# Casting in whole pairs, thinner border writes and a new instruction order in a four-layer attention and convolution kernel

## The diff under test

- `cast(j)` issues its four quarters at once, and its halves go round three slots of two PSUM banks (banks 0-1, 2-3, 5-6) in place of two, so `cast(j)` waits only for the first half of pair j-1. Other PSUM users move to make room: the second residual accumulator to bank 7, the variances to banks 6 and 5 by turns.
- The border writes cover only the border: for keys and for values one strip of top and bottom rows and one of the sides, over all pairs, issued ahead of the group norm's powers.
- POOL sums neighbours in two steps, each released by the DVE product that it needs; the seventh neighbour always goes to PE (`out_single` for all four pairs), and `out_sums` comes in two parts.
- The lists of steps of PE, DVE and ACT are reordered, in layers 0 and 1 too (the value projection of layer 0 now precedes the first scores); `conv_weights` moves behind the feed-forward's relus.

```diff
-        quad = ctx.enter_context(nc.psum_tensor("quad", [128, 4, 512], F32))
-        low = [ctx.enter_context(nc.psum_tensor(f"bank{i}", [128, 512], F32)) for i in range(4, 6)]
-        duo = ctx.enter_context(nc.psum_tensor("duo", [128, 1024], F32))
-        bank = [quad[:, i, :] for i in range(4)] + [b[:, :] for b in low] + [duo[:, 0:512], duo[:, 512:1024]]
+        psum = ctx.enter_context(nc.psum_tensor("psum", [128, 8, 512], F32))
+        bank = [psum[:, i, :] for i in range(8)]
         S_BANK = bank[0:4]
         T_BANK = bank[4]
         O_BANK = bank[5]
         W_BANK = bank[6:8]
-        HEX_BANK = [bank[7], bank[6]]
-        D_BANK = bank[4:6]
+        HEX_BANK = bank[6:8]
+        D_BANK = [bank[4], bank[7]]
+        VARIANCE = [bank[6], bank[5]]
+        FF_BANKS = [(bank[0], bank[1]), (bank[2], bank[3])]
+        CONV1_BANKS = FF_BANKS
...
-        SEVENTH_ADDED = (0, 2)
+        SINGLE = 2
+        HALF_RUNS = len(HEX_RUNS)
+        CAST_BANK = (0, 2, 5)
...
-        def cast_half(h):
-
-            return quad[:, 2 * h:2 * h + 2, 0:NB * QTOK].rearrange("p q (k n) -> p k q n", k=NB)
+        def cast_half(u):
+
+            first = CAST_BANK[u % 3]
+            return psum[:, first:first + 2, 0:NB * QTOK].rearrange("p q (k n) -> p k q n", k=NB)
...
-            borders = [(buf, k, h) for buf, k in ((k2, 1), (v2, 2)) for h in range(GROUPS)]
+            for buf, k in ((k2, 1), (v2, 2)):
+                top_bottom, sides = buf[:, :, 0:PAD:PAD - 1, :], buf[:, :, 1:PAD - 1, 0:PAD:PAD - 1]
+                for strip, shape in ((top_bottom, (PAIRS, 2, PAD)), (sides, (PAIRS, SIDE, 2))):
+                    n = shape[0] * shape[1] * shape[2]
+                    g.tensor_scalar(strip, zeros[:, 0:n].rearrange("p (a b c) -> p a b c", a=shape[0], b=shape[1]),
+                                    col("in_proj_b", k), None, ALU.add).then_inc(kv2_border, 1)
...
-                buf, k, h = borders[j]
-                g.tensor_scalar(buf[:, 2 * h:2 * h + 2, :, :].rearrange("p a b c -> p (a b c)"),
-                                zeros[:, :], col("in_proj_b", k), None, ALU.add).then_inc(kv2_border, 1)
...
             for m in range(2 * PAIRS):
                 j, half = m // 2, slice(128 * (m % 2), 128 * (m % 2) + 128)
-                pool.wait_ge(avprod_sb, 2 * m + 2)
                 total, terms = value_sums[j][:, :, half], products[j][:, :, half]
-                ins = g.tensor_tensor(total, terms[:, 0:NB - 1:2, :], terms[:, 1:NB - 1:2, :], ALU.add)
-                if j in SEVENTH_ADDED:
-                    ins.then_inc(avsum_part, 1)
-                    pool.wait_ge(avsum_part, 2 * SEVENTH_ADDED.index(j) + m % 2 + 1)
-                    ins = g.tensor_tensor(total[:, 2, :], total[:, 2, :], terms[:, NB - 1, :], ALU.add)
-                ins.then_inc(avsum_sb, 1)
+                pool.wait_ge(avprod_sb, HALF_RUNS * m + 2)
+                g.tensor_tensor(total[:, 0:2, :], terms[:, 0:4:3, :], terms[:, 1:5:3, :], ALU.add).then_inc(avsum_sb, 1)
+                pool.wait_ge(avprod_sb, HALF_RUNS * m + 3)
+                g.tensor_tensor(total[:, 2, :], terms[:, 5, :], terms[:, 6, :], ALU.add).then_inc(avsum_sb, 1)
...
-            def weighted_values(j, h):
+            def weighted_values(j, h, runs=(0, 1, 2)):
 
                 dve.wait_ge(cast_ps, QUARTERS * j + 2 * h + 2)
-                tokens = slice(128 * h, 128 * h + 128)
-                for k0, run in zip(RUN_START, HEX_RUNS):
-                    k1 = k0 + len(run)
-                    ins = v.tensor_tensor(products[j][:, k0:k1, tokens], cast_half(h)[:, k0:k1, :, :],
-                                          hexview(v2, j, run, SIDE // 2, SIDE // 2 * h), ALU.mult)
-                ins.then_inc(avprod_sb, 2)
+                for r in runs:
+                    k0, k1 = RUN_START[r], RUN_START[r] + len(HEX_RUNS[r])
+                    v.tensor_tensor(products[j][:, k0:k1, 128 * h:128 * h + 128], cast_half(2 * j + h)[:, k0:k1, :, :],
+                                    hexview(v2, j, HEX_RUNS[r], SIDE // 2, SIDE // 2 * h), ALU.mult)                        .then_inc(avprod_sb, 1)
...
             keys0(0)
+            values0(0)
             maxes(0)
             maxes(1)
+            keys0(1)
+            normalise(0)
             maxes(2)
-            normalise(0)
-            keys0(1)
+            normalise(1)
             maxes(3)
-            normalise(1)
+            values0(1)
             normalise(2)
...
             key_products(3, (0,))
             weights(0)
+            key_products(3, (1,))
             key_products(2, (2,))
-            key_products(3, (1, 2))
+            key_products(3, (2,))
             weighted_values(0, 0)
+            weighted_values(0, 1)
             shifted_scores(1)
-            weighted_values(0, 1)
             weighted_values(1, 0)
+            weighted_values(1, 1)
             weights(1)
-            weighted_values(1, 1)
             weighted_values(2, 0)
             weighted_values(2, 1)
             weighted_values(3, 0)
             weighted_values(3, 1)
             layer_norm(0)
-            conv_weights()
             relu_ff(0, 0)
             relu_ff(0, 1)
             layer_norm(1)
             relu_ff(1, 0)
             relu_ff(1, 1)
+            conv_weights()
             layer_norm(2)
...
-            def cast(j, quarters=range(QUARTERS)):
+            def cast(j):
 
                 gr, jp = j // 2, j % 2
                 if j == 0:
                     pe.wait_ge(prep2_sb, 1)
                     pe.wait_ge(rows_sb, 1)
                 pe.wait_ge(att_sb, gr + 1)
-                for q in quarters:
-                    if j:
-                        pe.wait_ge(avprod_sb, QUARTERS * (j - 1) + 2 * (q // 2) + 2)
-                    mm(bank[q][:, 0:NB * QTOK], head_cast[quarter_rows(q), 2 * q + jp, :],
+                if j:
+                    pe.wait_ge(avprod_sb, HALF_RUNS * (2 * j - 1))
+                for q in range(QUARTERS):
+                    mm(bank[CAST_BANK[(2 * j + q // 2) % 3] + q % 2][:, 0:NB * QTOK], head_cast[quarter_rows(q), 2 * q + jp, :],
                        flat(att[quarter_rows(q), gr, :, :]), start=True, stop=True).then_inc(cast_ps, 1)
 
             def centre_input(gr):
 
-                pe.wait_ge((k2_sb, v2_sb)[gr], PAIRS)
+                pe.wait_ge(v2_sb, PAIRS)
+                if gr:
+                    pe.wait_ge(att_sb, GROUPS)
...
             def out_single(j):
 
                 o = D_BANK[j // 2][:, TOK * (j % 2):TOK * (j % 2) + TOK]
-                pe.wait_ge(avprod_sb, QUARTERS * j + QUARTERS)
-                mm(o, outc, products[j][:, NB - 1, :], start=False, stop=False)
-
-            def out_sums(j):
+                pe.wait_ge(avprod_sb, HALF_RUNS * (2 * j + 1) + 1)
+                mm(o, outc, products[j][:, SINGLE, :], start=False, stop=False)
+
+            def out_sums(j, last):
 
                 o = D_BANK[j // 2][:, TOK * (j % 2):TOK * (j % 2) + TOK]
-                pe.wait_ge(avsum_sb, 2 * j + 2)
-                for k in range(NB // 2):
-                    ins = mm(o, outc, value_sums[j][:, k, :], start=False,
-                             stop=j % 2 == 1 and k == NB // 2 - 1)
-                ins.then_inc(av_used, 1)
+                pe.wait_ge(avsum_sb, 4 * j + (4 if last else 3))
+                for r in (2,) if last else (0, 1):
+                    ins = mm(o, outc, value_sums[j][:, r, :], start=False, stop=last and j % 2 == 1)
+                if last:
+                    ins.then_inc(av_used, 1)
...
             def variance(n):
                 pe.wait_ge(sq_sb, n + 1)
-                if n:
-                    pe.wait_ge(lnv_sb, n)
+                if n < GROUPS:
+                    pe.wait_ge(avprod_sb, HALF_RUNS * 2 * (PAIRS - 1))
                 else:
-                    pe.wait_ge(att_sb, GROUPS)
-                mm(bank[6], table["mean64"], sq[:, n % 2, :], start=True, stop=True).then_inc(var_ps, 1)
+                    pe.wait_ge(lnv_sb, n - 1)
+                mm(VARIANCE[n % 2], table["mean64"], sq[:, n % 2, :], start=True, stop=True).then_inc(var_ps, 1)
...
             project0(0)
+            project0_values(0)
             scores(0)
             scores(1)
             project0(1)
-            project0_values(0)
+            project0_values(1)
             transposes(0)
...
             centre_input(0)
-            cast(0, (0, 1))
+            cast(0)
             head_sums(2)
             head_sums(3)
-            cast(0, (2, 3))
+            cast(1)
+            out_single(0)
+            out_sums(0, False)
+            out_sums(0, True)
+            exp_sums(1)
+            out_single(1)
+            out_sums(1, False)
+            cast(2)
             centre_input(1)
-            cast(1, (0, 1))
-            exp_sums(1)
-            cast(1, (2, 3))
-            out_sums(0)
-            cast(2, (0, 1))
-            out_single(1)
-            cast(2, (2, 3))
-            out_sums(1)
```

(143 more changed lines are left out.)

## What the kernel has to compute

```python
def L0(x):   # attention over the 256 positions, 8 query channels
    q, k, v = relu(x @ wq + bq), relu(x @ wk + bk), x @ wv + bv
    return softmax(q @ k.T) @ v + x
def L1(x):   # group norm (32 groups), attention over 256 positions, 64 channels
    h = group_norm(x)
    q, k, v = h @ Wq + bq, h @ Wk + bk, h @ Wv + bv
    return x + (softmax(q @ k.T * C ** -0.5) @ v) @ Wo + bo
def L2(x):   # 8 heads of 8 channels; each position sees 7 neighbours on a hexagonal grid
    kv = gather_hex(x)                              # zero vectors outside the image
    q, k, v = x @ wq.T + bq, kv @ wk.T + bk, kv @ wv.T + bv
    att = softmax(sum_over_head(q * k) / sqrt(8))   # over the 7 neighbours
    x = layernorm(x + (att * v summed over neighbours) @ out_w.T + out_b)
    return layernorm(x + relu(x @ w1.T + b1) @ w2.T + b2)
def L3(x):   # 1x1 conv to 128, grouped 3x3 conv, 1x1 conv to 64, batch norms, residual
    h = relu(bn1(conv1x1(x)))
    h = relu(bn2(conv3x3_grouped(h)))
    return relu(conv1x1(h) + x)
out = L3(L2(L1(L0(x))))
```

## Where the time went without the edit

| what | before |
|---|---|
| device time, median of three runs | 110.3 us |
| profiled execution: time, span | 110.36 us, 108.3 us |
| PE busy, share of the span | 98.4 us, 91% |
| DVE busy | 70.6 us, 65% |
| ACT busy | 54.2 us, 50% |
| POOL busy | 31.8 us, 29% |
| chain that ended last: PE, DVE, ACT, POOL | 54%, 25%, 7%, 5% |
| DVE busy between 10 and 50 us, in stretches of 10 us | 9.42, 8.70, 8.60, 9.39 us |
| DVE busy in 62 to 68 us and 68 to 74 us | 4.08, 4.71 us |
| four border writes on POOL: start, duration | 20.01, 2.01; 25.14, 2.02; 28.89, 1.98; 33.82, 1.91 us |
| group of out-sum products of one pair on PE (3 products) | 1.56 us |
| group norm's power on POOL, each | 0.56 to 0.57 us |

### One profiled run, no edit

The page is one execution under the profiler, slowest core; times in us unless marked ns, Lnnn a source line. Parts: engine busy times, 40 slices in busy tenths (PEclk is TensorE's granted clock), DMA queues, the critical chain, the costliest instruction groups (busy, mean ns, idle before and its releaser), DMA issues.

```text
span 108.3 us, 2233 instructions
## 1 busy us (share of the span) xinstructions
PE 98.4 (91%) x834; PEld 51.9 (48%) x834; DVE 70.6 (65%) x166; ACT 54.2 (50%) x143; POOL 31.8 (29%) x46
## 2 busy tenths in 40 slices
PE   4978899899978999999989999999999998999960
PEld 1435768475646565453822563555322222467420
DVE  2029989989799958999999785498222522200292
ACT  2317969957989799991700400242367454200220
POOL 8960000919547910000004634962000201100000
PEclk9999999999999999999999999999999999999999
DMA  2991000000000000000000000000000000000005
GB/s 82 286 395 60 0 0 0 6 3 3 0 0 0 6 0 0 0 6 0 0 0 0 0 0 6 0 0 0 0 0 0 3 0 9 0 0 6 0 0 194
DMA packets 1594, 2.88 MB, mean 27 GB/s; under 512 B 176, under 2 KB 1200, under 8 KB 1584
## 3 DMA queue, kind: packets, MB, share of 16 engines
q1 hardware_dynamic: 1152, 2.09, 5.4%
q10 hardware_dynamic: 432, 0.67, 2.0%
HBM read 2.23 MB, written 0.52 MB: 25 GB/s over the span
## 4 chain that ended last, share of the span: by engine, by line
PE 54%; DVE 25%; ACT 7%; POOL 5%; issue 5%; POOLq 0%; ACTq 0%; DVEq 0%
PE quad L1097 6%; PE quad L1192 5%; PE bank L1117 4%; PE quad L933 4%; PE quad L1156 4%; DVE probn L672 4%; DVE nmax L663 3%; PE bank L1171 3%; PE bank L944 3%; ACT prob L438 3%; PE duo L1143 3%; PE bank L964 3%; PE duo L1192 3%; DVE ffh L262 2%; DVE ffh L741 2%
## 5 line engine op out<-in xcount | busy, mean ns | idle before, releaser
L438 ACT ACTIVATE prob<-quad,nmax 128x256 f32<-128x256 f32 x32 | 15.0, 483 | 2.5 <-DVE nmax L663 2.3
L944 PE MATMUL bank<-pv,probn 128*128 128x128 f32 x64 | 10.3, 283 | 1.7 <-DVE probn L672 1.1
L663 DVE TENSOR_REDUCE nmax<-quad 128x2 f32<-128x512 f32 x16 | 10.6, 682 | 1.5 <-PE quad L933 1.5
L672 DVE TENSOR_SCALAR probn<-prob,rrec 128x256 f32<-128x256 f32 x32 | 11.1, 390 | 0.6
L445 ACT ACTIVATE probT<-bank 128x512 f32<-128x512 f32 x16 | 9.6, 603 | 3.4 <-PE bank L944 3.2
L944 PEld LDWEIGHTS bank<-pv,probn 128*128 128x128 f32 x64 | 6.9, 141 | 6.1 <-DVE probn L672 3.7
L1192 PE MATMUL quad<-pads,ctaps 32*32 32x512 f32 x144 | 9.2, 595 | 0.0
L1192 PE MATMUL bank<-pads,ctaps 32*32 32x512 f32 x72 | 9.2, 596 | 0.0
L516 ACT ACTIVATE sq<-bank,prep2t 128x512 f32<-128x512 f32 x4 | 2.7, 687 | 12.3 <-PE bank L1117 9.3
L933 PE MATMUL quad<-k,q 32*128 32x256 f32 (+1 forms) x64 | 8.1, 400 | 0.9 <-ACT q L431 0.7
L1192 PE MATMUL duo<-pads,ctaps 32*32 32x512 f32 x72 | 8.8, 593 | 0.0
(11 more groups left out here) (184 smaller groups left out, 206.3 us busy)
## 6 DMA issues: line engine op xcount, KB each, us to landing
p<-in_p SPq DMA_DIRECT2D x1, 1012.5 KB, 7.0
xT<-in_xT SPq DMA_DIRECT2D x4, 128.0 KB, 4.0
p<-in_p ACTq DMA_DIRECT2D x1, 448.0 KB, 5.1
out_dram<-xT SPq DMA_DIRECT2D x1, 256.0 KB, 2.1
out_dram<-xT SPq DMA_DIRECT2D x2, 128.0 KB, 1.7
pv<-in_pv ACTq DMA_DIRECT2D x1, 128.0 KB, 3.2
p<-in_p ACTq DMA_DIRECT2D x1, 74.5 KB, 3.0
```

The source lines that it names most:

```text
L438: s.activation(prob[:, n % 3, b, :], S_BANK[n % 4][:, b * TOK:(b + 1) * TOK], ACT.Exp, bias=nmax[:, n, b:b + 1], accum_out=rsum[:, n, b:b ...
L663: v.tensor_reduce(nmax[:, n, :], S_BANK[n % 4].rearrange("p (b m) -> p b m", b=BLK), AX.X, ALU.max, negate=True).then_inc(max_ready, 1)
L672: v.tensor_scalar(probn[:, n % 2, b, :], prob[:, n % 3, b, :], rrec[:, n, b:b + 1], None, ALU.mult).then_inc(norm_done, 1)
L944: ins = nc.tensor.transpose(T_BANK[:, mb * TOK + b * 128:mb * TOK + b * 128 + 128], probn[:, n % 2, b, mb * 128:mb * 128 + 128], ident)
```

## Timing with the edit

Run time went down by 3.2%.

The changed kernel takes 107.27 us (median of four runs, 106.53 to 107.92), the kernel before 110.78 us in the same comparison: a ratio of 0.968, 95% interval 0.962 to 0.975. The profiled executions took 110.36 and 106.53 us. Some executions of a kernel are longer than its others by a per cent or more; the ratios leave them out, the medians do not.

The account below looks back on a forecast made before the run. DVE was taken to bound up to 50 us, PE and DVE by mutual waits from 55 to 73 us, then PE. 110.3 - 1.7 - 2.0 - 0.1 = 106.5 us, with 8 chances in 10 for 104.3 to 108.6 us.

Parts of the forecast that it names:

- the later conv weights: At the end, where PE sets the pace: moving the conv weights later costs about 0.1 us.
- The prediction's 2.6 us: Between 55 and 73 us: three casts issued whole save PE about 2.6 us.
- two more single products of the out projection: Between 55 and 73 us, on PE: two more single products cost 1.0 us.
- The walk through the new lists: Between 55 and 73 us: the weighted values end 2.0 us earlier, and the feed-forward moves with them.
- DVE's wait ahead of its products of pair 2: The 1.08 us wait stays, as the second group's weights now come right before that cast.
- that ahead of pair 3's: DVE's 1.22 us wait ahead of pair 3's products shrinks to some 0.2 us.
- PE and DVE wait for each other: Between 55 and 73 us: neither engine alone sets the pace; PE and DVE wait for each other.
- the split of the gain ahead of the first cast: Up to 50 us: 1.7 us gained of the 2.2 us from border writes, nothing from the reordering as a whole.
- the strips' term: Up to 50 us: border strips in place of long border writes gain 1.7 of 2.2 us of slowed DVE steps.
- the order, put at nothing: The reordering of steps as a whole was forecast to gain or cost nothing.
- The value projection ahead of the first scores: At the start: it costs about 0.4 us and gives DVE's copies other places.
- The prediction's strongest way to a loss: Layers 0 and 1 gain some 4 us of waits, POOL's sums eat the cast's gain: about 112 us; slower had 0.04.

## Afterwards

### Why the prediction was right in its sum and wrong in one of its terms

The prediction gave 106.5 us, 3.8 us less than the 110.3 us before: 1.7 us gained ahead of the first cast (a cast spreads the attention weights over the channels on PE), 2.0 us between the first cast and the feed-forward, and 0.1 us for smaller gaps less the later conv weights. The kernel took 107.27 us, 3.5 us less than the 110.78 us of the kernel before beside it (ratio 0.968, 0.962 to 0.975). The two traces, at 110.36 and 106.53 us, have gains of 1.5 and 2.2 us in the two stretches and 0.05 us behind them.

- **The main cause is PE's list between the first cast and the feed-forward, 2.2 of the 3.7 us that the trace shows.** With the changed kernel's part from the first cast on, and everything ahead of it as before, this stretch took 15.90 us in place of 18.10 us and the kernel 0.976 (0.970 to 0.983) of its time before. Two things in it are shown to count. Four quarters issued together take 1.03 us and two take 1.02 us, so whole casts save PE three half casts: issued apart again, three slots kept, the stretch is 2.89 us longer and the time 1.8 us. The prediction's 2.6 us for them was low already by its own rows: 3 x (2 x 1.02 - 1.03) is 3.0 us. And the third slot keeps PE from waiting for DVE: with two slots the stretch is 2.06 us longer, at most 0.2 us of it by a lower clock in that execution, and the time 1.4 us, with a wait of 1.06 us ahead of the last cast. The two don't add up to the gain, as each was measured by taking it from the changed kernel, and two more single products of the out projection were put on PE (about 1 us by the prediction's count; the trace has four of 0.59 to 0.70 us). Those products, POOL's sums in two steps and the new places of the out projection's sums were not measured alone.
- **The Trainium skill, "TensorEngine Tiling (Array Packing)", section "Key Properties",** states that tiles of the array operate independently, so that different tiles can load and multiply in parallel. The trace agrees for quarters of 32 rows: 1.03 us for four of them, 1.02 us for two.
- **The walk through the new lists held.** The prediction went through the lists of PE and DVE step by step: DVE's wait ahead of its products of pair 2 was to stay (1.08 us before, 1.24 us after) and that ahead of pair 3's to shrink from 1.22 to 0.2 us; it vanished. The walk gave 2.0 us, and 2.2 were measured. The prediction's sentence that PE and DVE wait for each other is true of the kernel before; in the changed kernel PE's list alone is the chain from 55.15 us to the feed-forward, and DVE waits for it.
- **The step that failed is the split of the gain ahead of the first cast.** By the prediction POOL's long border writes lengthen DVE's steps by 2.2 us, the thin strips in their place gain 1.7 us of it, and the new order of steps gains nothing. The strips alone, in the kernel before, brought the first cast forward by 1.2 us (55.43 to 54.23 us, and 54.25 us in a second run) and the time down to 0.991 (0.987 to 0.995). With the long writes put back into the changed kernel the first cast came at 54.57 us, only 0.6 to 0.95 us later than with the strips (53.62 to 53.94 us in three traces), though DVE's steps were some 2.5 us longer there; the time, 0.968 of that before (0.959 to 0.977), is too coarse to show it. So the new order is worth 0.3 to 0.6 us beside the strips and 0.86 us without them. That 1.7 us were forecast and 1.5 to 1.8 us came is luck: the strips' term was some 0.5 us too large, and the order, put at nothing, made up for it.
- **Where the rest of the slower steps went:** into DVE's own waits. With the strips alone DVE got 1.32 us ahead of the kernel before by 31 us, and then waited 0.73 us for PE's scores and 0.16 us for ACT, where it had not waited before. In the changed kernel DVE waits 0.22, 0.36 and 1.10 us for PE and ACT at three places between 22 and 39 us; with the long writes put back the first two are gone and the third is 0.61 us, so that 1.1 us of the slower steps fell into them. DVE was busy for 8.6 to 9.4 of each 10 us, but it was not the bound in all of them. Counted from the first scores on PE, which start at 7.29 us in that trace and at 7.54 us in the changed kernel's, the long writes cost 0.88 us; some 0.6 us of the 2.5 were not followed step by step.
- **The value projection ahead of the first scores** was put at 0.4 us at the start. The first scores start at 6.88 us before and at 7.54 us in the changed kernel's trace, but at 7.22 to 7.29 us in three other traces with the same steps on PE ahead of them, so that some 0.4 us is the projection's and the rest belongs to that execution. Still the first cast comes earlier, so the new order made up for it.
- **Behind the feed-forward's start** the two kernels take 32.33 and 32.28 us to DVE's last step. The later conv weights, put at a loss of 0.1 us, cost nothing that shows.
- **The prediction's strongest way to a loss did not come:** new waits of a score round trip, some 4 us of them, ahead of the first cast, and PE held up by POOL's sums ahead of the third cast. DVE's longest wait between 10 us and the first cast is 1.10 us (1.06 us before), and PE goes on without an idle stretch into the third cast at 62.89 us, so POOL's sums don't hold it up.

### What to carry to other kernels

When an engine's steps run slower beside another engine's work, count as gain only what is left after the waits that stand in the same stretch: here half of 2.2 us, and 0.6 to 0.95 of 2.5 us in a new order of steps. When matmuls on different quarters of the array stand apart in an in-order list, look whether they can be issued together: here that was worth about the time of one half for each of three casts (2.89 us in all), and it needed a free slot that let a cast start before the reader of the last one was done. Two parts of a change that worked on one stretch did not add up (1.2 and 0.86 us alone, 1.5 to 1.8 us together); two that lie one behind the other on the chain did within the intervals, 0.991 times 0.976 being 0.967 where the whole change gave 0.968.

### What the runs showed of the hardware

- While POOL reads and writes SBUF in a border write, DVE's tensor_scalar steps from SBUF to SBUF take longer, but are not held up to its end. In the kernel before a border write lasted from 28.89 to 30.87 us; the group-norm step started at 28.93 us and took 0.90 in place of 0.41 us, and a pair of normalisations behind it was done at 31.01 us. Beside another border write, from 25.14 to 27.16 us, a maximum, which reads PSUM, took its usual 0.68 us and the group-norm statistics, which read SBUF, their usual 0.43 us. POOL's writes took 1.91 to 2.02 us with such steps beside them or without.
- The Trainium skill, "SBUF — State Buffer", section "Who interferes with whom", has a DVE instruction in a two-port mode, which a tensor_scalar can enter and a reduction cannot, and a GpSimd instruction share a pair of ports as an exclusive lock, the later one blocked for the whole of the other. Which steps are hit agrees with the trace, that the later one is blocked does not: the group-norm step that began 0.04 us behind the border write ended 1.04 us ahead of that write's end. No row shows which mode these steps ran in.
- A strip costs POOL more for each element than a whole buffer: two strips of 144 and 128 elements on each partition took 1.29 to 1.31 us together, 4.8 ns an element, a whole buffer of 648 took 1.91 to 2.02 us, about 3.0 ns.
